# Another order of work on all engines in the first two chunks of a recommendation tower, and outer products added by VectorE from PSUM

## The edit

For chunks 0 and 1 the written order changes on GpSimd, ScalarE, VectorE and TensorE. TensorE's `outer(0)` moves from half unit 12 of chunk 0 to half unit 2 of chunk 1, `outer(1)` from half unit 6 to 8 of chunk 1, layer 0 of chunks 2 and 3 comes earlier, and the transpose of chunk 5's embeddings (`turn_x0(5, 1)`) moves from half unit 1 to 4 of chunk 1. ScalarE no longer copies the outer products of chunks 0 and 1 from PSUM to zo_sb; VectorE adds them from zo_ps into acc (`add_zo`), the first one's while chunk 1 is being summed, and only then closes the sum of chunk 0 (`finish_z`). ScalarE's `relu12(0)` moves to the end of its list, behind `take_chunk(5)`. Twelve more transposes of a constant (`keep_warm`) stand around the two transposes ahead of chunk 0.

```diff
--- before.py
+++ after.py
@@ -666,19 +666,19 @@
                 gather(0, f)
             sum0(0)
             rest0(pool, nc.gpsimd, 1)
-            product_out(pool, nc.gpsimd, 0, 0)
             product0(pool, nc.gpsimd, 2)
-            rest_out(pool, nc.gpsimd, 0, 0)
             sum0(1)
             rest0(pool, nc.gpsimd, 2)
             product0(pool, nc.gpsimd, 3)
-            hidden_lo(1, 1)
-            product_out(pool, nc.gpsimd, 1, 1)
+            product_out(pool, nc.gpsimd, 0, 0)
             sum0(2)
             rest0(pool, nc.gpsimd, 3)
-            rest_out(pool, nc.gpsimd, 1, 1)
+            hidden_lo(1, 1)
+            rest_out(pool, nc.gpsimd, 0, 0)
+            product_out(pool, nc.gpsimd, 1, 1)
             product0(pool, nc.gpsimd, 4)
             sum0(3)
+            rest_out(pool, nc.gpsimd, 1, 1)
             rest0(pool, nc.gpsimd, 4)
             steps = 11
             for c in range(1, NCH - 1):
@@ -901,32 +901,30 @@
             take_x0(0, 0, 0)
             product_hi_first(0)
             product_hi_first(1)
-            take_near(2, 0)
             take_z0(0)
             relu0(0)
             hidden_hi_first()
+            take_near(2, 0)
             take_chunk(3)
             product_hi(1, 1)
             take_near(3, 1)
             take_chunk(4)
             take_z0(1)
             relu0(1)
-            pairs_hi(0, 0)
+            product_hi(2, 0)
             take_near(4, 0)
-            product_hi(2, 0)
-            take_x0(1, 1, 1)
-            hidden_hi(1, 1)
-            take_zo(0, 0)
             take_z0(2)
             relu0(2)
             product_hi(3, 1)
-            pairs_hi(1, 1)
-            relu12(0)
+            pairs_hi(0, 0)
+            take_x0(1, 1, 1)
+            hidden_hi(1, 1)
             take_chunk(5)
             take_z0(3)
             relu0(3)
+            pairs_hi(1, 1)
             product_hi(4, 0)
-            take_zo(1, 1)
+            relu12(0)
             for c in range(1, NCH - 2):
                 step1(c)
 
@@ -1041,39 +1039,46 @@
                         nc.vector.scalar_tensor_tensor(
                             out=to, in0=part, scalar=scale, in1=to if f >= 2 else zo_sb[:, u, f * O:(f + 1) * O],
                             op0=ALU.mult, op1=ALU.add).then_inc(summed, 1)
-                    if k == NU - 1 and q:
+                    if k == NU - 1 and q and not (late and n == 0):
                         finish_z(n, u, F * n0 + done[second, F - 1])
                     between(2 * pos + q)
 
             def finish_z(n, u, done):
                 dve.wait_ge(summed, done)
                 wait(dve, z1_relu, n)
-                if isinstance(n, int) and n < LATE:
-                    dve.wait_ge(zo_copied, n + 1)
-                    for part in (0, 1):
-                        nc.vector.tensor_tensor(acc[:, u, part, :], acc[:, u, part, :], zo_sb[:, u, part * O:(part + 1) * O],
-                                                ALU.add).then_inc(zo_added, 1)
-                    dve.wait_ge(zo_added, 2 * n + 2)
                 nc.vector.tensor_tensor(z1_sum[:], acc[:, u, 0, :], acc[:, u, 1, :], ALU.add).then_inc(z_done, 1)
+
+            def add_zo(n, done):
+                dve.wait_ge(zo_mm, n + 1)
+                dve.wait_ge(summed, done)
+                nc.vector.tensor_tensor(acc[:, n, 0, :], zo_ps[:, 0:O], acc[:, n, 0, :], ALU.add).then_inc(zo_added, 1)
+                nc.vector.tensor_tensor(acc[:, n, 1, :], zo_ps[:, O:2 * O], acc[:, n, 1, :], ALU.add).then_inc(zo_copied, 1)
+                dve.wait_ge(zo_added, n + 1)
+                dve.wait_ge(zo_copied, n + 1)
 
             def step1(c, u):
                 def between(q):
                     if isinstance(c, int) and c < LATE:
                         if (c, q) == (0, 3):
                             z0_add(1)
-                        if (c, q) == (0, 5):
+                        if (c, q) == (0, 4):
                             turn0(1, 1)
-                        if (c, q) == (0, 13):
+                        if (c, q) == (0, 9):
                             z0_add(2)
+                        if (c, q) == (0, 11):
+                            turn0(2, 0)
                         if (c, q) == (1, 0):
-                            turn0(2, 0)
+                            z0_add(3)
+                        if (c, q) == (1, 1):
+                            add_zo(0, F)
+                            finish_z(0, 0, F)
                         if (c, q) == (1, 2):
-                            z0_add(3)
-                        if (c, q) == (1, 4):
                             turn0(3, 1)
-                        if (c, q) == (1, 6):
+                        if (c, q) == (1, 5):
                             turn1(0, 0)
-                        if (c, q) == (1, 9):
+                        if (c, q) == (1, 7):
+                            add_zo(1, F + 4 * UNIT)
+                        if (c, q) == (1, 10):
                             z0_add(4)
                         if (c, q) == (1, 12):
                             turn0(4, 0)
@@ -1216,17 +1221,17 @@
                             layer0(1)
                         if (c, q) == (0, 6):
                             turn_x0(4, 0)
-                        if (c, q) == (0, 12):
+                        if (c, q) == (0, 10):
+                            layer0(2)
+                        if (c, q) == (1, 0):
+                            layer0(3)
+                        if (c, q) == (1, 2):
                             outer(0)
-                        if (c, q) == (0, 14):
-                            layer0(2)
-                        if (c, q) == (1, 1):
+                        if (c, q) == (1, 4):
                             turn_x0(5, 1)
-                        if (c, q) == (1, 3):
-                            layer0(3)
-                        if (c, q) == (1, 6):
+                        if (c, q) == (1, 8):
                             outer(1)
-                        if (c, q) == (1, 10):
+                        if (c, q) == (1, 11):
                             layer0(4)
                         if (c, q) == (1, 14):
                             outer(2)
@@ -1286,10 +1291,12 @@
             keep_warm(WARM // 2)
             pe.wait_ge(w0_done, 1)
             layer0(0)
+            keep_warm(WARM // 3)
             pe.wait_ge(z0_relu, 1)
             transpose(h0_ps[0], z0_pos[:, 0:GA]).then_inc(h0_turned, 1)
             pe.wait_ge(h0_stacked, 1)
             transpose(h0_ps[1], h0_rows).then_inc(h0_turned, 1)
+            keep_warm(WARM // 6)
             step1(0, 0)
             step1(1, 1)
             over_pairs(pe, 2, NCH - 4, step1)
```

## What the kernel has to compute

```python
e = jnp.stack([tbl_f[ids[:, f]] for f in range(39)], axis=1)      # 512 x 39 x 16
x0 = e; h = e; xs = []
for W, b in ((W0, b0), (W1, b1), (W2, b2)):                       # W0: 200x39x39, W1 and W2: 200x39x200
    z = jnp.einsum('bfd,bgd,ofg->bod', x0, h, W) + b[None, :, None]
    h = jax.nn.relu(z)
    xs.append(h)
z = jnp.sum(jnp.concatenate(xs, axis=1), axis=2)                  # 512 x 600
h = jnp.concatenate([z, dense_ctx], axis=1)
h = jnp.maximum(h @ W_top1 + b_top1, 0.0)
h = jnp.maximum(h @ W_top2 + b_top2, 0.0)
y = h @ W_top3
```

## The kernel as it stood

| what | before |
|---|---|
| time, median of 3 runs | 2448.37 us (2444.32 to 2448.71) |
| the profiled execution: its time, its span | 2444.93 us, 2443.2 us |
| TensorE matmuls busy | 2357.8 us (97%) |
| VectorE busy | 1915.5 us (78%) |
| GpSimd busy | 1443.9 us (59%) |
| ScalarE busy | 572.5 us (23%) |
| share of TensorE in the chain of work that ended last | 93% |

### Profiler output for the unedited kernel

The page is one execution under the profiler, slowest core; times in us unless marked ns, Lnnn a source line. Parts: engine busy times, 40 slices in busy tenths (PEclk is TensorE's granted clock), DMA queues, the critical chain, the costliest instruction groups (busy, mean ns, idle before and its releaser), DMA issues.

```text
span 2443.2 us, 46467 instructions
## 1 busy us (share of the span) xinstructions
PE 2357.8 (97%) x11709; PEld 2059.9 (84%) x11709; DVE 1915.5 (78%) x5381; ACT 572.5 (23%) x1448; POOL 1443.9 (59%) x1041
## 2 busy tenths in 40 slices
PE   0799999999999999999999999999999999999999
PEld 0688888888888888888887888888888888888886
DVE  5577777777888777888887888788887888888884
ACT  4222222222222222222223111111111111111111
POOL 7488876788768887676667444344443444434440
PEclk9899999999999999999999999999999999999999
DMA  6343333433444334444446321222212212122110
GB/s 174 79 95 80 86 79 80 89 81 86 89 100 91 82 86 89 100 104 106 98 101 162 89 55 44 52 51 45 55 44 52 53 44 55 44 52 53 43 41 1
DMA packets 429819, 183.84 MB, mean 75 GB/s; under 512 B 148473, under 2 KB 427354, under 8 KB 429763
## 3 DMA queue, kind: packets, MB, share of 16 engines
q1 hardware_dynamic: 424771, 182.00, 32.6%
q0 software_dynamic: 4992, 1.29, 0.5%
HBM read 160.06 MB, written 23.10 MB: 75 GB/s over the span
## 4 chain that ended last, share of the span: by engine, by line
PE 93%; POOL 2%; DMA 2%; issue 1%; DVE 1%; SPq 1%; ACT 0%; DVEq 0%; ACTq 0%; POOLq 0%
PE y_ps L1204 18%; PE y_ps L1205 18%; PE y_ps L1207 18%; PE y_ps L1206 18%; PE zo_ps L1188 9%; PE zo_ps L1189 4%; PE z_ps L1178 3%; PE z_ps L1179 2%; POOL area L376 1%; DMA area<-w_dram 1%; POOL po_lo L380 1%; PE zo_ps L1190 1%; SPq L421 0%; PE xa_ps L1161 0%; PE y_ps L1333 0%
## 5 line engine op out<-in xcount | busy, mean ns | idle before, releaser
L1041 DVE SCALAR_TENSOR_TENSOR acc<-y_ps,x,acc 128x200 f32<-128x200 f32 x4736 | 1649.9, 417 | 416.3 <-PE y_ps L1207 400.6
L1204 PE MATMUL y_ps<-w_hi,hT 128*128 128x500 f32 (+1 forms) x2048 | 800.3, 391 | 4.2 <-DMA w_st<-w_stack 2.8
L1205 PE MATMUL y_ps<-w_hi,hT 128*128 128x500 f32 (+1 forms) x2048 | 787.4, 384 | 0.0
L1207 PE MATMUL y_ps<-w_st,hT 126*128 126x500 f32 (+1 forms) x2048 | 786.7, 384 | 0.0
L1206 PE MATMUL y_ps<-w_lo,hT 128*128 128x500 f32 (+1 forms) x2048 | 785.4, 383 | 0.0
L639 POOL TENSOR_TENSOR hT<-h_raw,hT 128x128 fp32r<-128x128 f32 x127 | 59.0, 465 | 747.9 <-ACT hT L835 747.9
L1204 PEld LDWEIGHTS y_ps<-w_hi,hT 128*128 128x128 f32 x2048 | 390.0, 190 | 69.3 <-issue 3.2
L1207 PEld LDWEIGHTS y_ps<-w_st,hT 126*128 126x128 f32 x2048 | 385.9, 188 | 70.3
L1206 PEld LDWEIGHTS y_ps<-w_lo,hT 128*128 128x128 f32 x2048 | 385.5, 188 | 70.0
L1205 PEld LDWEIGHTS y_ps<-w_hi,hT 128*128 128x128 f32 x2048 | 390.0, 190 | 57.9
L380 POOL TENSOR_TENSOR po_lo<-area,po_hi 128x1280 fp32r<-128x1280 f32 x128 | 382.3, 2987 | 43.3 <-ACT po_hi L842 42.7
(11 more groups left out here) (117 smaller groups left out, 1431.3 us busy)
## 6 DMA issues: line engine op xcount, KB each, us to landing
area<-z_turned SPq DMA_DIRECT2D x384, 175.5 KB
area<-x_turned SPq DMA_DIRECT2D x63, 409.5 KB
z_turned<-z_turn SPq DMA_DIRECT2D x512, 28.0 KB, 1.6
h_raw<-z_turned SPq DMA_DIRECT2D x127, 64.0 KB
h_raw<-z_turned SPq DMA_DIRECT2D x381, 21.0 KB
area<-w_dram SPq DMA_DIRECT2D x38, 200.0 KB, 4.1
near_out<-x_turned SPq DMA_DIRECT2D x128, 58.5 KB
area<-z_turned SPq DMA_DIRECT2D x128, 58.5 KB
```

What stands on the lines that cost most here:

```text
L1041: nc.vector.scalar_tensor_tensor(out=to, in0=part, scalar=scale, in1=to if f >= 2 else zo_sb[:, u, f * O:(f + 1) * O], op0=ALU.mult, op1=A ...
L1204: nc.tensor.matmul(y, hT[:, u, 0, :], w_hi[:, cols], start=True, stop=False)
L1205: nc.tensor.matmul(y, hT[:, u, 1, :], w_hi[:, cols], start=False, stop=False)
L1207: nc.tensor.matmul(y, hT[0:RS, u, 2, :], w_st[0:RS, cols], start=False, stop=True).then_inc(y_done, 1)
```

## Forecast, written ahead of the run

TensorE was taken to set the end: 8.2 + 4.1 + 5.5 = 17.8 us saved, less 2 to 3 us of new waiting, was put at some 14.5 us of gain, giving 2434 us, range 2428 to 2442 us.

## On the chip

Change in run time: -0.47%.

| what | before | after |
|---|---|---|
| median of 6 runs | 2447.85 us (2444.32 to 2449.24) | 2436.56 us (2432.79 to 2438.68) |
| ratio after to before | | 0.9953, 95% interval 0.9941 to 0.9966 |
| span of the profiled execution | 2443.2 us | 2434.1 us |

The change takes 11.3 us off the median; by the ratio of the runs it is 0.47%. The page of after gives the busy times (share of the span, instructions). No engine is busy for noticeably less time than before, so the time came, in the main, out of waits.

A forecast was written before the change was run, and what follows sets the result against it.

The forecast's parts named there:

- The forecast's own terms: Chunks 0 and 1: TensorE waits of 8.2 and 4.1 us plus 5.5 us of low clock, 17.8 us, less 2 to 3 us new waiting.
- The two waits of TensorE: Before the transpose of chunk 5's embeddings, 8.2 us, and in outer(0) for GpSimd's low parts, 4.1 us; both attacked.
- That they come off the time: What the first two chunks save on TensorE should come off the time, unless the engines feeding it fall behind afterwards.
- That GpSimd's work would move forward with TensorE's: At outer(2) and outer(3): waits for GpSimd's low parts stay about as they are, leaving some 14.5 us of gain.
- The new wait at the start of chunk 1: Chunk 1's hidden state not quite there, as hidden_lo(1, 1) stands behind other GpSimd work: 2 to 3 us of new waiting.
- The low clock: Clock of 0.77 and 0.50 after both waits, 0.79 at the start of chunk 0: about 5.5 us counted as gain.
- The additions from PSUM: VectorE's two additions in chunk 0's closing, 5.07 us together while GpSimd was busy, are read from PSUM instead.
- The feared case: Chunk 1: late GpSimd holds VectorE, TensorE lacks free banks and runs at low clock; about 2455 us; slower by over 0.2%: 0.04.

## Looking back

### Why the prediction was right in direction and range, and where its sum was off

The main cause of the 11.3 us is that GpSimd's product for the outer product of chunk 2 starts 11.0 us earlier (60.0 us after a mark in the trace before, 49.0 after; the mark is TensorE's transpose of chunk 2's embeddings, ahead of layer 0 of chunk 0), and with it the low parts for which TensorE waits twice before it runs full. It starts earlier because the two things that it waits for no longer stand behind the closing of chunk 0's sum (two additions of the outer product, and the sum of the two parts), which took VectorE 7.1 us. One is its rows from DRAM, which are made from the turn of chunk 2's z0 on VectorE. The other is GpSimd itself, which first has work to do that needs z0 of chunk 3, and that came behind the copy of chunk 5's embeddings on ScalarE and TensorE's transpose of it. Taking the kernel before and moving only the copy ahead of relu12(0) gave 2445.41 beside 2446.17 us, only the turn ahead of the closing 2444.40 beside 2444.91, and both 2438.09 beside 2446.17: 8.1 us for the pair, next to nothing for either. The intervals of the ratios would still allow a gain of 2.2 us for the copy and 4.6 us for the turn, but in the traces outer(3) came no earlier with either (1.3 and 0.8 us later from the mark) and 6.6 us earlier with both. That is shown. What the other 3 us or so come from is not separated. The whole change also starts chunk 0 2.1 us earlier from the mark (6.4 instead of 8.5 us), since ScalarE no longer waits for a store ahead of z0 of chunk 0 (4.73 us before); it adds transposes there, and the clock granted in 68 to 76 us is 1.00 instead of 0.79. No run takes any of these alone.

- The direction and the range held: 2434 us was forecast in 2428 to 2442, 2436.56 was measured. The gain was 11.3 us where some 14.5 were forecast. (The forecast's own terms, 17.8 us less 2 to 3, give 14.8 to 15.8.)
- The two waits of TensorE (8.2 us for chunk 5's embeddings, 4.1 us ahead of outer(0)) went, as forecast. That they come off the time was the step that failed. With the copy moved alone, the first fell from 8.18 to 1.62 us, the time stayed, and the wait of outer(2) rose from 1.61 to 6.49 us. What the wait of outer(0) is worth by itself, no run shows.
- That GpSimd's work would move forward with TensorE's was taken for granted, and the sum stood on it. It held in the changed kernel, where the last waits for low parts stayed near their sizes (outer(3): 2.12 us before, 1.96 after). With the copy moved alone it did not: TensorE's stalled transpose of chunk 5's embeddings came 7.2 us earlier from the mark (47.3 before, 40.1 then), GpSimd's product for chunk 2 only 1.0 us. It held only since the change moved the turn of chunk 2's z0 as well, which the prediction did not name. To that extent the nearness of the number was luck.
- The new wait at the start of chunk 1 was put at 2 to 3 us; it is 6.82 us. The list on GpSimd was read rightly, but not that its product0(3) idles 6.83 us for the far rows of chunk 3 first. The changed kernel with the product of chunk 0's outer product (product_out(0, 0)) put into that gap had the wait cut to 4.66 us and outer(3) where it was, 80.2 us after the mark, as the rows of chunk 2 then came last. In the changed kernel as it is, two paths end together at GpSimd's product for chunk 2: its rows from DRAM, and the path from the new wait through outer(0) to ScalarE's high parts (2.54 us of waiting) and GpSimd's low parts of chunk 1 (3.08 us).
- The sum left out a wait that went too: at the start of chunk 0 TensorE stood 3.30 us for ScalarE's z0 of chunk 0 before, and 0.35 us after. All of TensorE's waits between 60 and 160 us add up to 21.6 us before and 13.0 us after.
- The low clock was put at 5.5 us, as if all of it were won back. By the same product of busy time and missing clock, after still loses 3.61 x 0.46 + 8.00 x 0.18 = 3.1 us, behind the new wait (0.54 in 92 to 100 us, 0.82 in 100 to 108 us).
- The additions from PSUM are fast, as the prediction took for granted: put alone into the kernel before, they took 0.37 and 0.36 us beside a busy GpSimd, against 5.06 us for the two from SBUF. The Trainium skill, SBUF — State Buffer, section "SBUF: two separate sides", says that a VectorE operation with two SBUF inputs and a GpSimd operation that reads SBUF take the same port pair in turn, each for its whole length. The trace agrees: GpSimd was busy in all 5.10 us from 102.3 to 107.4 us of the trace before, and the same two additions of chunk 1, at 139.09 us, took 1.07 us together where GpSimd was busy for about 0.6 us of that time. By themselves the fast additions gave 2.5 us; the two moves in the order gave 8.1.
- The feared case, VectorE held by waits inside chunk 1 until TensorE has no free bank, did not come: VectorE waited 1.64 us for outer(0) and 1.50 us for outer(1), and TensorE did not stand for VectorE in that stretch.

### What to carry to other kernels

Before adding up the waits of the busiest engine, follow the last wait of the stretch back: if an operation on another engine is held back by two late things (an operand, and the work ahead of it on its engine), taking away one of them may buy nothing, and both together may buy most of the gain. Where each engine has one written order, look for a slow operation with unrelated calls behind it, above all calls that start a store and a load. The additions beside a busy GpSimd were far cheaper with one input in PSUM than with both in SBUF (0.73 against 5.06 us), but moving what stands behind the slow one was worth more here than making it fast.

### What had not been expected

- The store of the turned z0 took 4.33 us to its first read when it was issued right behind the load of far rows (409.5 KB), and 2.98 us when it was issued 4.3 us behind it. Two more kernels show the same: 4.92 us right behind the load (the changed kernel with product_out(0, 0) earlier), 2.96 us when it came 3.7 us behind it (the kernel before with both moves). What holds it up is not shown.
- The third addition of the closing (z_sum from two parts of acc, both in SBUF) took 2.12 us beside a busy GpSimd and 0.37 us in after, where GpSimd was idle.
- From the start of outer(3) to the end of the span the eight profiles took 2286.4 to 2290.3 us (before 2289.1, after 2290.0, both moves 2286.4), though that work is the same in all of them. From 160 to 1160 us and from 1660 to 2430 us TensorE is busy for all but at most 0.5 us in every one. Between 1160 and 1660 us it stands for 4.2 us (both moves) to 7.2 us, and the clock granted around that pause differs from trace to trace (0.83 to 1.00 in 1320 to 1340 us). Why it differs is not shown; it is why the kernels are compared by the start of outer(3) and not by spans.
